# Cross-attention of layer 2: eight chunks of probabilities added on VectorE before their sums over keys, and maxima spread by products with a repeated column

## The edit

Of the 13 chunks, the probabilities of the first eight are added elementwise on VectorE into M, by seven additions that stand after the subtractions of chunks 4 to 10; TensorE sums M over the keys once, at chunk 11, and sums only chunks 8 to 12 on their own. The maxima are no longer turned into a row, masked with the identity on VectorE and spread by ones; each head's column of maxima is read 128 times as the weights of a product with the identity, half by half as the maxima are reduced. The projection of the next queries moves behind these products.

```diff
--- before.py
+++ after.py
@@ -362,12 +362,9 @@
                 use("turn", b, 1, "dve")
                 if b + 1 < B:
                     use("context", b + 1, 1, "act")
-                use("row", b, 0, "dve")
-                if b + 1 < B:
-                    order += [("query", b + 1, 0, 0, "queries")]
                 order += [("shift", b, 0, 1, "act"), ("shift", b, 1, 2, "act")]
                 if b + 1 < B:
-                    order += [("norm", b + 1, 0, 1, "act")]
+                    order += [("query", b + 1, 0, 0, "queries"), ("norm", b + 1, 0, 1, "act")]
                 if b > 0:
                     order += [("values", b - 1, 0, 1, "act"), ("out", b - 1, 0, 1, "dve")]
                 if b == TERNARY:
@@ -382,6 +379,7 @@
         ROOTS2 = ((0, B - 1), (B - 1, B), (0, 4), (4, B))
         TURNED_BY = ("dve",) * 5 + ("act", "dve", "act")
         SUMS = 1
+        ADDED, ADDED_FROM, ADDED_USED = 8, 4, 11
         VALUES_TURNED, PROJECTED, QUERIES_TURNED, CARRIED = 1, 4, 9, 11
         VALUES_COPIED = 3
         TERNARY, SCALED = B - 2, 8
@@ -1084,6 +1082,13 @@
                 filled(m)
 
 
+            def column_sums(probs, r, stop):
+                for h in range(H):
+                    at = 32 * (h % 4)
+                    m = mm(psum[at:at + 32, 4 + h // 4, GROUP:GROUP + T], ones[0:r, 0:32],
+                           probs[:, h * T:(h + 1) * T], start=False, stop=stop)
+                return m
+
             g = LATE1
             turn_context(0, 0)
             pe.wait_ge(sem("late_by_dve"), STEP["late_normalised"])
@@ -1145,19 +1150,16 @@
                     filled(m)
                 if b + 1 < B:
                     turn_context(b + 1, 1)
-                pe.wait_ge(sem("a2_max_ready"), b + 1)
-                s = fill("row", b, 0)
-                filled(pe.transpose(bank(2 * s, 16, T), stat[0:T, 0, 0:16], ident[0:T, 0:T]))
+                for half in range(2):
+                    pe.wait_ge(sem("a2_max_ready"), 2 * b + half + 1)
+                    s = fill("shift", b, half)
+                    for k in range(8):
+                        h = 8 * half + k
+                        m = mm(bank(2 * s + k // 4, 128, GROUP)[:, (k % 4) * T:(k % 4 + 1) * T],
+                               stat[0:T, 0, h:h + 1].broadcast_to([T, 128]), ident[0:T, 0:T])
+                    filled(m)
                 if b + 1 < B:
                     project_queries(b + 1)
-                for half in range(2):
-                    pe.wait_ge(sem("a2_shift_ready"), 2 * b + half + 1)
-                    s = fill("shift", b, half)
-                    for i in range(2):
-                        j = 2 * half + i
-                        m = mm(bank(2 * s + i, 128, GROUP), ones[0:16, :], M[0:16, j * GROUP:(j + 1) * GROUP])
-                    filled(m)
-                if b + 1 < B:
                     norms(b + 1, 0)
 
                 for c in range(13):
@@ -1175,10 +1177,11 @@
                         m = mm(bank(4 + j, D, GROUP), chunk(b, c), S_all[0:r, c, j * GROUP:(j + 1) * GROUP],
                                start=c == 0, stop=c == 12)
 
-                    for h in range(H):
-                        at = 32 * (h % 4)
-                        m = mm(psum[at:at + 32, 4 + h // 4, GROUP:GROUP + T], ones[0:r, 0:32],
-                               S_all[0:r, c, h * T:(h + 1) * T], start=False, stop=c == 12)
+                    if c == ADDED_USED:
+                        pe.wait_ge(sem("a2_probs_added"), b + 1)
+                        column_sums(M[0:CK, :], CK, False)
+                    if c >= ADDED:
+                        m = column_sums(S_all[0:r, c, :], r, c == 12)
                     if c == 12:
                         m.then_inc(sem("a2_keys_used"), 1)
                     if c == VALUES_TURNED and b > 0:
@@ -2400,6 +2403,13 @@
                 dve.tensor_copy(attended2[:, b * D:(b + 1) * D], bank(2 * ring.slot_of("out", b, 0), T, D)
                                 ).then_inc(ring.emptied["dve"], 1)
 
+            def add_probs(b, c):
+                dve.wait_ge(sem("a2_probs_ready"), b * 14 + c + 2)
+                i = link(dve.tensor_tensor(M[0:CK, :], S_all[0:CK, 0, :] if c == 1 else M[0:CK, :],
+                                           S_all[0:CK, c, :], ALU.add))
+                if c == ADDED - 1:
+                    dve.sem_inc(sem("a2_probs_added"), 1)
+
             def take_shares(b):
                 dve.wait_ge(ring.full, ring.full_count("sum", b, 0))
                 link(dve.reciprocal(shares2[:, :], bank(2 * ring.slot_of("sum", b, 0), T, H)))
@@ -2503,15 +2513,7 @@
                                            slot(ring.slot_of("turn", b, half), T, 4 * CK)
                                            .rearrange("p a (h k) -> p a h k", h=4), AX.X, ALU.max))
                     dve.sem_inc(ring.emptied["dve"], 1)
-                dve.sem_inc(sem("a2_max_ready"), 1)
-                dve.wait_ge(ring.full, ring.full_count("row", b, 0))
-
-                for half in range(2):
-                    link(dve.tensor_tensor(M[0:16, 8 * half * T:8 * (half + 1) * T].rearrange("p (h q) -> p h q", h=8),
-                                           bc(bank(2 * ring.slot_of("row", b, 0), 16, T), [16, 8, T], 1),
-                                           bc(ident[0:16, 8 * half:8 * (half + 1)], [16, 8, T], 2), ALU.mult))
-                    dve.sem_inc(sem("a2_shift_ready"), 1)
-                dve.sem_inc(ring.emptied["dve"], 1)
+                    dve.sem_inc(sem("a2_max_ready"), 1)
                 if b > 0:
                     divide_values(b - 1)
 
@@ -2524,6 +2526,8 @@
                     r = rows[c]
                     dve.tensor_tensor(S_all[0:r, c, :], S_all[0:r, c, :], mB[0:r, :], ALU.subtract
                                       ).then_inc(sem("a2_scores_shifted"), 1)
+                    if ADDED_FROM <= c < ADDED_FROM + ADDED - 1:
+                        add_probs(b, c - ADDED_FROM + 1)
                     if c == 1 and b + 1 < B:
                         sum_key_squares(b + 1, 0)
                     if c == 2 and b == TERNARY:
```

## The program it belongs to

```python
def rmsnorm(x, gamma, eps=1e-08):
    n = jnp.linalg.norm(x, axis=-1, keepdims=True) * x.shape[-1] ** (-0.5)
    return x / jnp.maximum(n, eps) * gamma
xn = layernorm(x, ln_x_g, ln_x_b)            # the context: 8 x 1444 x 128
ln = layernorm(latents, ln_l_g, ln_l_b)      # the tokens: 8 x 100 x 128
q = (ln @ Wq).reshape(b, m, h, d).transpose(0, 2, 1, 3)
kv = jnp.concatenate([xn @ Wkv, ln @ Wkv], axis=1)
kv = kv.reshape(b, n + m, 2, h, d)
k = kv[:, :, 0].transpose(0, 2, 1, 3)
v = kv[:, :, 1].transpose(0, 2, 1, 3)
qn = rmsnorm(q, qn_g) * scale
kn = rmsnorm(k, kn_g)
sim = jnp.einsum('bhid,bhjd->bhij', qn, kn)
sim = jnp.where(padded_mask[:, None, None, :], sim, max_neg)
attn = jax.nn.softmax(sim.astype(jnp.float32), axis=-1).astype(sim.dtype)
out = jnp.einsum('bhij,bhjd->bhid', attn, v)
out = out.transpose(0, 2, 1, 3).reshape(b, m, h * d)
return out @ Wout + bout
```

## Baseline

| what | before |
|---|---|
| median time of 3 runs | 2359.66 us |
| time of the profiled execution | 2358.81 us |
| span of the profiled execution | 2357.0 us |
| mean granted clock of TensorE | 0.925 of full speed |
| busy: TensorE, VectorE, ScalarE, GpSimd | 2107.4, 1542.8, 1202.7, 569.8 us |
| chain that ended last: TensorE, VectorE, ScalarE, issue | 57%, 27%, 7%, 6% of the span |
| subtractions of layer 2 (L2525), x96 | 201.3 us busy, 2137 ns mean |
| the same, shortest, median and longest | 1810, 1820 and 5085 ns |

### Profiler output for the unedited kernel

The page is one execution under the profiler, slowest core; times in us unless marked ns, Lnnn a source line. Parts: engine busy times, 40 slices in busy tenths (PEclk is TensorE's granted clock), DMA queues, the critical chain, the costliest instruction groups (busy, mean ns, idle before and its releaser), DMA issues.

```text
span 2357.0 us, 44414 instructions
## 1 busy us (share of the span) xinstructions
PE 2107.4 (89%) x18360; PEld 1330.4 (56%) x18360; DVE 1542.8 (65%) x2330; ACT 1202.7 (51%) x2328; POOL 569.8 (24%) x207
## 2 busy tenths in 40 slices
PE   3799989998889988769999999999999999977698
PEld 2466666665666665434555555555555555545576
DVE  6566666666667776647787786868686858625621
ACT  1255445454545554336584756666575748422233
POOL 2110011011111110324353543343443515000000
PEclk6799999999999997669999999999999999887799
DMA  5445443344334532000000000000000000015100
GB/s 92 63 70 87 56 55 53 52 62 57 51 55 67 88 45 82 15 0 1 9 6 1 13 1 14 1 14 1 14 1 14 1 1 14 1 42 167 40 1 8
DMA packets 100904, 83.23 MB, mean 35 GB/s; under 512 B 44253, under 2 KB 96350, under 8 KB 100318
## 3 DMA queue, kind: packets, MB, share of 16 engines
q1 hardware_dynamic: 99838, 80.25, 20.3%
q10 hardware_dynamic: 864, 0.15, 0.1%
HBM read 40.63 MB, written 0.41 MB: 17 GB/s over the span
## 4 chain that ended last, share of the span: by engine, by line
PE 57%; DVE 27%; ACT 7%; issue 6%; POOL 1%; DMA 1%; DVEq 0%; ACTq 0%; SPq 0%; POOLq 0%
PE psum L721 54%; DVE M L2491 6%; DVE n L2336 4%; DVE arena L2260 3%; ACT arena L1599 2%; DVE arena L2476 2%; POOL rk L1783 1%; ACT arena L1509 1%; ACT arena L1459 1%; DVE stat L2502 1%; DVE n L2337 1%; DVE arena L2255 1%; DVE M L2510 1%; PE psum L907 1%; ACT arena L1463 1%
## 5 line engine op out<-in xcount | busy, mean ns | idle before, releaser
L1509 ACT ACTIVATE arena<-psum 121x800 f32<-121x800 f32 (+2 forms) x400 | 334.7, 840 | 371.4 <-PE psum L721 369.5
L1783 POOL TENSOR_TENSOR rk<-n,exponents 121x16 f32<-121x16 f32 (+1 forms) x112 | 347.7, 3105 | 512.1 <-DVEq L2338 512.1
L1599 ACT ACTIVATE arena<-psum,rk 121x100 f32<-121x100 f32 (+2 forms) x1248 | 311.0, 363 | 64.3 <-POOL rk L1783 47.1
L2255 DVE CUSTOM_DVE_ANT_0 arena<-psum,arena 100x722 bf16<-100x722 f32 x256 | 225.2, 908 | 139.4 <-PE psum L721 133.3
L721 PE MATMUL psum<-qeff,xkT 128*121 128x400 f32 (+2 forms) x832 | 297.9, 501 | 1.2 <-DVEq L2481 0.5
L2260 DVE TENSOR_REDUCE arena<-psum 100x1 f32<-100x722 f32 x256 | 225.1, 906 | 110.1 <-PE psum L721 106.9
L721 PE MATMUL psum<-arena 121*9 121x100 f32 (+3 forms) x6916 | 287.1, 262 | 6.7 <-ACT arena L1721 4.8
L721 PEld LDWEIGHTS psum<-qeff,xkT 128*121 128x121 f32 (+2 forms) x832 | 149.6, 182 | 152.7 <-issue 116.1
L721 PE MATMUL psum<-late,xkT 128*121 128x512 f32 (+2 forms) x448 | 226.5, 630 | 6.6 <-DVEq L2481 2.7
L721 PEld LDWEIGHTS psum<-arena 121*9 121x9 f32 (+3 forms) x6916 | 182.8, 98 | 66.3 <-ACT arena L1721 9.3
L1624 ACT ACTIVATE arena<-arena,kbias 121x1600 f32<-121x1600 f32 (+1 forms) x88 | 142.8, 1627 | 131.7 <-DVE arena L2525 130.2
(11 more groups left out here) (519 smaller groups left out, 3059.9 us busy)
## 6 DMA issues: line engine op xcount, KB each, us to landing
ctxT<-in_ctxT SPq DMA_DIRECT2D x17, 722.0 KB, 5.2
late<-arena SPq DMA_DIRECT2D x48, 181.5 KB, 6.0
arena<-arena SPq DMA_DIRECT2D x48, 181.5 KB, 6.5
late<-arena SPq DMA_DIRECT2D x48, 179.5 KB, 7.3
arena<-arena SPq DMA_DIRECT2D x48, 179.5 KB, 7.5
arena<-in_e_W SPq DMA_DIRECT2D x2, 2048.0 KB, 13.0
early<-in_ctxT SPq DMA_DIRECT2D x5, 722.0 KB, 6.0
ctxk<-in_ctx SPq DMA_DIRECT2D x5, 665.5 KB
```

What stands on the lines that cost most here:

```text
L1509: act.activation(P3[0:r, d % PROBS, :].rearrange("p (a k) -> p a k", a=2), slot(s, r, GROUP), ACT.Exp).then_inc(ring.emptied["act"], 1)
L1599: i = act.activation(S_all[0:r, c, h * T:(h + 1) * T], bank(2 * s + k // 4, r, GROUP)[:, (k % 4) * T:(k % 4 + 1) * T], ACT.Copy, scale=rk[ ...
L1783: pool.tensor_tensor(rk[0:r, at, :], n2[0:r, at, :], exponents[0:r, 0, :], ALU.pow).then_inc(sem("a2_norms_inverted"), 1)
L2255: i = dve.tensor_tensor_reduce(masked[:, n % 2, :, :], slot(s, T, KQ), mask_rows[:, k0:k0 + 2 * KQ].rearrange("p (a k) -> p a k", a=2), 1. ...
```

## Timing with the edit

The edit cost 1.4% of the run time.

The changed kernel takes 2392.03 us, median of four runs from 2388.79 to 2393.2; the kernel before took 2357.51 us beside it. The ratio is 1.0144, with a 95% interval of 1.0126 to 1.0162: 34 us slower, where 29 us faster was forecast and the range ended at 2352.

The account below looks back on a forecast made before the run. Six layer 2 batches were to turn VectorE-bound and return some 1.5 us each, the last two nearly 10 each: 9 + 20 = 29 us, so 2331 us, range 2305 to 2352.

Parts of the forecast that it names:

- The way through the front: Layer 2, ready maxima to first whole subtraction and weighing: both about 4 to 5 us earlier without the maxima's round trip.
- VectorE's end: Batch 2's last subtraction on VectorE: moved from 1417.5 by -5 and +12.7 us of additions, to about 1425.
- The step that failed: End of batch 2: after the last subtraction, exponential 1.63 us and last chunk's rounds 2.95 + 0.82 us, ending about 1430.5.
- VectorE's idle time: End of batch 2: VectorE sits 14.36 us after its last subtraction, until TensorE lets it go at 1431.83.
- The gain on TensorE: Layer 2's sums over the keys: thirteen rounds a batch become six, 7 x 0.82 = 5.7 us off TensorE.
- the 10 us forecast for TensorE alone: Each layer 2 batch, counting TensorE only: gives back about 10 us, the kernel 80.
- The last two batches: Layer 2 batches without a later context to normalise on VectorE: return nearly 10 us each, 20 together.
- The way to slower that was named: Layer 2: GpSimd stretches additions, gaps lower TensorE's clock; six batches 4 us later, two gain 4 each; 2376 us; slower 0.10.

## Review

### Why the prediction was wrong

The main cause: the seven additions of a batch stand on VectorE between the subtractions, so that TensorE has to wait for the late chunks, above all for chunk 10 of the 13. With the same products on TensorE, all 13 rounds of sums among them, the kernel took 2396.77 us with the additions and 2339.45 without: they cost 57 us. About half of that is their place: with the additions behind the last subtraction the kernel took 2367.31 us, 25 less than the changed kernel's 2392.03. TensorE's waits for the exponentials of layer 2 rose from 2.0 to 65.3 us with the change, of which 28.5 were left when the additions were cut to 16 columns; and a batch, from its ready maxima to the copy of its weighed contexts, went from 63.7 to 69.1 us in the mean of batches 1 to 5.

- **The way through the front was right, its size a little too large.** A gain of 4 to 5 us was put on the way from the maxima to the subtractions and the weighing, read from batch 2, where TensorE had run at a granted clock of 0.50. In batch 2 the gain was 4.1 us to the first whole subtraction and 4.3 to the weighing; in the mean of batches 1 to 5 it was 3.6 and 3.3, and about 1 us to the weighing in batches 0 and 7, where the products that spread the maxima ran at a granted clock of 0.50 and 0.57 (7.1 and 6.3 us instead of 3.8). With that half of the change alone the kernel took 2339.45 us, 20 less than before.
- **VectorE's end was right.** The sum put the last subtraction at about 1425 in a batch whose maxima were ready at 1367.08, so 58 us after them. It came 58.6 us after them in batches 1 to 5, and 64.2 in batch 0. Without additions it came 46.0 us after them in batches 1 to 5, so the additions moved it by 12.5 us, where 12.7 were counted.
- **The step that failed is the next one:** that the batch ends with the last chunk's exponential, weighing and sums, 5.4 us after the last subtraction. It ended 10.2 us after it in batches 1, 3, 4 and 5, 11.9 in batch 2 and 12.1 in batch 0. In batch 2 the last three subtractions, with one addition between them, end within 5.5 us of each other, but TensorE needs 3.7 us for each of their chunks (2.88 for the weighing, 0.82 for the sums), 2.0 us for the next queries and 0.7 for the sum of M; chunk 10 itself ran 1.7 us longer there, at a granted clock of 0.63. So in batches 1 to 5 the wait that sets the end is the one for chunk 10, from which 13.9 us are left (15.6 in batch 2), and ahead of chunk 10 stand six of the seven additions; in batch 0 it is the one for chunk 9. The miss of 4.8 to 6.7 us a batch makes 32 of the 63 us between forecast and result (29 faster and 34 slower). Of the rest, 11 are the last two batches, 6 the late last subtraction of batch 0, and about 5 that batch 2, from which the sum was read, was 0.9 us longer before than the mean of the six; some 9 us are smaller terms.
- **VectorE's idle time was misread.** It sat idle for 14.36 us before the end of batch 2, and that was taken as room for 12.7 us of additions. The room lies behind the last subtraction. The additions were put ahead of it, so that most of the idle time is still there (11.88 us), and TensorE waits instead. With the same additions behind the last subtraction the kernel took 2367.31 us, 25 less; it still stayed 28 us above the kernel without them, since VectorE then ends the batch itself (TensorE waits up to 3.6 us for the added probabilities).
- **The gain on TensorE was hardly there to be taken in six of the batches.** 5.7 us a batch were counted for the sums. With additions of only 16 columns, so that the sums leave out most of chunks 1 to 7, the kernel took 2317.38 us, and the weighing in batches 1 to 5 was 1.0 us shorter than with all sums on TensorE and no additions: TensorE already ran close behind VectorE at chunk 10. In batches 6 and 7, from the maxima to the copy, the same kernel returned 9.9 and 7.9 us, so that the 10 us forecast for TensorE alone was near where VectorE leaves room. With the additions kept and all sums back on TensorE, the kernel took 2396.77 us, the same within the intervals. Only batch 7, where VectorE has no later context to normalise, showed the time of the sums (59.4 instead of 52.2 us of weighing).
- **The last two batches** were to return 10 us each. From the maxima to the copy batch 7 did return 7.9 us; batch 6 returned 1.1, for there VectorE empties a PSUM slot only after its last subtraction, and TensorE waits 4.9 us for it (the wait for L2379) ahead of chunk 10.
- **The way to slower that was named** (additions stretched by GpSimd, and a lower clock) is there, but is not the cause. Its figures, six batches 4 us later and two that gain 4 each, came near what was measured, 6.4 us later and 4.5 gained, by luck. The 56 additions took 121.4 us instead of 56 x 1.82 = 101.9, while the subtractions took 9.2 us less than before (192.1 for 201.3): 10 us of VectorE over six batches, and yet its last subtraction moved by no more than the unstretched 12.5 us. TensorE's granted clock in batch 2 was 0.72 of full speed between 1419 and 1431, in which it waited 3.1 us for chunk 7, and the eight records of chunk 10's weighing took 4.65 us instead of 2.95. But putting the sums back raised the granted clock of that weighing from 0.90 to 0.97 and moved batches 1 to 5 by only 0.7 us in the mean, the length of the sum of M that this kernel leaves out.

What stays open: why TensorE's granted clock is lower in the scores' stretch when the additions come last (0.97 to 0.99, and 1.3 us a batch), and whether fewer additions, or additions in the last batch alone, would pay; neither was tried.

### What to carry to other kernels

Idle time of a feeding engine counts only where it stands in that engine's order: work put into it must stand behind everything that the bound engine still waits for, and if its result is needed before the end, as here, it can still end the stage itself (28 us lost). When a feeder is delayed, look for the wait that leaves the most work behind it, not for the last one; here chunk 10 with 13.9 us to go, not chunk 12 with 3.7. Read a sum from more than one batch: batch 2, with its stretch at a lower clock, was 0.9 us longer than the mean of the six. And before work is moved off an engine, see how close behind it the next limit runs: 5.7 us off TensorE were worth 1.0 in batches 1 to 5, because VectorE was that near.

### What was not expected of the hardware

- An addition of 121x16, 168 ns at the median, took 3.42 us while GpSimd multiplied a context; one of 121x1600 took 5.06 us instead of 1.82. What the wait costs does not depend on the size of the instruction that is held up, but on how much of GpSimd's product is left: the small one ended 0.04 us after that product (1403.44), the large one 1.68 us after it (1436.20), and in a case with 2.0 us of the product left a subtraction took 3.66 us. The rows, of batch 2 with additions of 16 columns and of batch 2 of the changed kernel:

```profile
1398.87 4.57 POOL L1771 TENSOR_TENSOR ctxk<-ctxk,w_lnxg 128x1536 f32<-128x1536 f32 x1
1400.06 3.42 DVE L2408 TENSOR_TENSOR M<-M,arena 121x16 f32<-121x16 f32 x1
...
1403.52 3.44 POOL L1773 TENSOR_TENSOR ctxk<-ctxk,w_lnxb 128x1536 f32<-128x1536 f32 x1
1404.98 3.66 DVE L2527 TENSOR_TENSOR arena<-arena,mB 121x1600 f32<-121x1600 f32 x1 [0.24 <-DVE xn L2353]
```

```profile
1409.93 3.90 POOL L1779 TENSOR_TENSOR stat<-stat,exponents 128x12 f32<-128x12 f32 x1 [8.54 <-DVEq L2037]
1411.62 1.83 DVE L2408 TENSOR_TENSOR M<-M,arena 121x1600 f32<-121x1600 f32 x1
...
1431.29 4.91 POOL L1773 TENSOR_TENSOR ctxk<-ctxk,w_lnxb 128x1536 f32<-128x1536 f32 x1
1432.82 5.06 DVE L2408 TENSOR_TENSOR M<-M,arena 121x1600 f32<-121x1600 f32 x1
```

  The Trainium skill, page "SBUF — State Buffer", section "Who interferes with whom", says that a VectorE instruction with two SBUF inputs contends with a GpSimd instruction that reads SBUF; the rows with GpSimd's products agree. Its small powers (L1779, 128x12, 3.90 us) read SBUF too and held up nothing in these rows: the addition beside them took 1.83 us.
- Reading one column 128 times as weights cost little. The sixteen products that spread a batch's maxima, 32 records, took 3.81 us, 119 ns a record. Turnings of the same shape with ordinary weights took 0.85 us for 8 records, 106 ns, and products of another shape, with 128 columns to move, 1.91 us for 16 records, 119 ns. All are in the timeline of the changed kernel in batch 2, at a granted clock of 1.00 (2.4 GHz):

```profile
1386.88 3.81 PE L719 MATMUL psum<-ident,stat 100*128 100x100 f32 x32
...
1399.55 0.85 PE L1064 MATMUL psum<-ident,wideA 100*128 100x100 f32 x8
...
1413.14 1.91 PE L719 MATMUL psum<-late,xnT 128*100 128x128 f32 x16
```
